# One-hot matrices on ScalarE, a fourth hot chunk, shifted quad pairs and a last tile on unused matmul places, in a DLRM tower

### What is the reference?

```python
# ids (2048, 40); tbl_f (1000, 1250, 12500 or 125000 rows, 32); L0_rec_W (780, 32, 32)
e = stack([tbl_f[ids[:, f]] for f in range(40)], axis=1)      # (2048, 40, 32)
I, J = triu_indices(40, k=1)                                  # 780 pairs
z = einsum('bke,kef,bkf->bk', e[:, I], W, e[:, J])            # (2048, 780)
h = concatenate([z, dense_ctx], axis=1)                       # (2048, 796)
h = maximum(h @ W_top1 + b_top1, 0)                           # 512
h = maximum(h @ W_top2 + b_top2, 0)                           # 256
y = h @ W_top3                                                # (2048, 1)
```

### What does the change do?

- Group 0 has four hot chunks in place of three; chunk 1 is now gathered in every group, and chunks 0, 2, 3 and 4 are the hot ones (group 3 still has two).
- Of the one-hot matrices for the hot chunks 4 to 8 of the list (groups 1 and 2), every second one is made by ScalarE: `Abs(row - id)`, and then `Relu(1 - that)`.
- The quads run as 0, (1, 2), (3, 4), ..., 199 in place of (0, 1), (2, 3), ...; diagonal quads sit at other places; the side work is laid out anew.
- The z tiles hold 8 quads each, and the last one 2. The 8 rows per unit of the last tile are copied by 16 small DMAs over four row bands, and for three of four output parts layer 1 multiplies them with four 32x32 matmuls in the places where a diagonal quad pairs a field with itself; those four matmuls of the quad are left out. This is done for groups 0 to 2.
- The dense inputs go into unused rows of three z tiles, by eight DMAs per group in place of one.
- Tables and spread ids are loaded into 128 partitions in place of 125, and one wait between loads at the start is gone.

```diff
-HOT = [3, 3, 3, 2]
+HOT = [4, 3, 3, 2]
-HOT_IDS = [0, 1, 3]
+HOT_IDS = [0, 2, 3, 4]
-ORDER = BY_SIZE[:2 * FPC] + BY_SIZE[3 * FPC:4 * FPC] + BY_SIZE[2 * FPC:3 * FPC] + BY_SIZE[4 * FPC:]
+ORDER = BY_SIZE[:FPC] + BY_SIZE[4 * FPC:5 * FPC] + BY_SIZE[FPC:4 * FPC] + BY_SIZE[5 * FPC:]
-QUADS = [(c, c_i) for c in range(CHUNKS) for c_i in list(range(c)) + [c] * (c % 2)]
+DIAGONAL_AT = {1: 1, 3: 2, 5: 0, 7: 0, 9: 9}
+QUADS = []
+for _c in range(CHUNKS):
+    _partners = list(range(_c))
+    if _c in DIAGONAL_AT:
+        _partners.insert(DIAGONAL_AT[_c], _c)
+    QUADS += [(_c, _c_i) for _c_i in _partners]
...
-    return 0 if q < FIRST_TILE else 1 + (q - FIRST_TILE) // 8
+    return q // TILE_QUADS
...
+ACT_FIRST, ACT_LAST = (4, 3), (8, 7)
+def on_act(h, kk):
+    return ACT_FIRST <= (h, kk) <= ACT_LAST and kk % 2 == 1
...
+RESTS = {}
+for _g in range(1, GROUPS):
+    for _m, _q in enumerate([q for q in range(N_QUADS) if is_diagonal(q)][1:4]):
+        RESTS[_g * N_QUADS + _q] = (_g - 1, _m)
+def layer1_tiles(g, m):
+    return Z_TILES - ((g, m) in RESTS.values())
...
+BEFORE += turn(0, 1)
+place(0, 0, hot_chunk(0, 2)[:2])
+place_pairs(0, 0, 2, hot_chunk(0, 2)[2:])
+place_pairs(0, 2, 2, hot_chunk(0, 3))
+place_pairs(0, 4, 5, hot_chunk(1, 0))
+place_pairs(0, 9, 4, hot_chunk(1, 1))
+place_pairs(0, 13, 5, hot_chunk(1, 2))
...
 def sums_first(n):
-    return (n - 1) % N_QUADS in TILE_ENDS or sum(step[0] != "turn" for step in SIDE[n]) < 2
+    return all(step[0] == "turn" for step in SIDE[n])
...
+ACT_BUILDS = [max(HOT_QUADS[_n - OH_SLOTS] // 2 * 2 + 3, HOT_QUADS[_n] - 6) if on_act(_h, _kk) else None
+              for _n, (_, _h, _kk) in enumerate(HOT_STEPS)]
...
-                sp.dma_start(idh[:HOT_P, h % IDH_SLOTS, :, :].rearrange("p f b -> p (f b)"),
-                             ids_half[h:h + 1, :].to_broadcast([HOT_P, FPC * B])).then_inc(s_idh[h % IDH_SLOTS], 16)
+                sp.dma_start(idh[:, h % IDH_SLOTS, :, :].rearrange("p f b -> p (f b)"),
+                             ids_half[h:h + 1, :].to_broadcast([P, FPC * B])).then_inc(s_idh[h % IDH_SLOTS], 16)
...
+            def spread_rest(g):
+                sp.wait_ge(s_z_out, (g + 1) * Z_TILES)
...
+                for r in range(FPC):
+                    for u in range(FPC):
+                        sp.dma_start(z_t[E * r + REST * u:E * r + REST * u + REST, SPREAD_SLOT, :],
+                                     z_t[E * u:E * u + REST, REST_SLOT, :]).then_inc(s_rest, 16)
...
             second_half_of_first_table()
-            sp.wait_ge(s_tab[0], 2 * 16)
...
+            def build(n):              # on ScalarE; the waits for ids and for a free slot stand ahead of it
+                for f, fields, slices in hot_runs(HOT_LIST[h][1], kk):
...
+                    act.activation(far[:HOT_P, f:f + fields, :], idh[:HOT_P, h % IDH_SLOTS, f:f + fields, :],
+                                   ACT.Abs, bias=row_no[:HOT_P, at:at + 1], scale=-1.0).then_inc(s_near, 1)
+                    act.wait_ge(s_near, made + 1)
+                    act.activation(onehot[:HOT_P, n % OH_SLOTS, f:f + fields, :], far[:HOT_P, f:f + fields, :],
+                                   ACT.Relu, bias=1.0, scale=-1.0).then_inc(s_hot_act, 1)
...
                 for h in range(len(HOT_STEPS)):
-                    if BUILD_QUADS[h] == n:
+                    if BUILD_QUADS[h] == n and not on_act(*HOT_STEPS[h][1:]):
                         build(h)
...
+                if n in RESTS:
+                    pe.wait_ge(s_rest, 16 * FPC * FPC * (RESTS[n][0] + 1))
+                    for r in range(FPC):
+                        m = RESTS[n][1]
+                        mm = pe.matmul(shared_ps[E * r:E * r + E, :], w1_rest_sb[E * r:E * r + E, E * m:E * m + E],
+                                       z_t[E * r:E * r + E, SPREAD_SLOT, :], start=False, stop=True)
+                    mm.then_inc(s_filled, 1)
                 if is_diagonal(q):
                     for r in range(FPC):
                         for s in range(FPC):
+                            if n in RESTS and r == s:
+                                continue
...
-            for n in range(0, ALL_QUADS, 2):
+            multiply(0)
+            for step in SIDE[0]:
+                side(step)
+            for n in range(1, ALL_QUADS, 2):
                 multiply(n)
...
-                if n >= 1 and sums_first(n):
+                if n == ALL_QUADS - 1 or sums_first(n):
                     add(n - 1)
                 for step in SIDE[n]:
                     side(step)
-                multiply(n + 1)
-                if n >= 1 and not sums_first(n):
-                    add(n - 1)
-                add(n)
-                for step in SIDE[n + 1]:
-                    side(step)
+                if n < ALL_QUADS - 1:
+                    multiply(n + 1)
+                    if not sums_first(n):
+                        add(n - 1)
+                    add(n)
+                    for step in SIDE[n + 1]:
+                        side(step)
```

More of the change, by code:

```diff
@@ L90, in z_pos @@
     return q - TILE_STARTS[z_tile(q)]
-assert FPC * FIRST_TILE <= DENSE_ROW
+DENSE_RUNS = [(z_tile(q), E * unit_of(q, s, s) + FPC * z_pos(q) + s)
+              for q in range(TILE_STARTS[-1]) if is_diagonal(q) for s in range(0, FPC, 2)]
+DENSE_TILES = sorted({t for t, _ in DENSE_RUNS})
+assert 2 * len(DENSE_RUNS) == DENSE
+REST = E // FPC
+REST_TILE = Z_TILES - 1
+assert FPC * (N_QUADS - TILE_STARTS[REST_TILE]) == REST
 SLOTS = 3
@@ L145, in table_at @@
     return sum(SLICES[:FPC * c + f])
+LATE_CHUNK = 3
+LATE_WORDS = (table_at(LATE_CHUNK + 1, 0) - table_at(LATE_CHUNK, 0)) * E
+assert HOT[0] == LATE_CHUNK + 1 and max(HOT[1:]) == LATE_CHUNK
 HOT_STEPS = [("hot", h, kk) for h, (g, c) in enumerate(HOT_LIST) for kk in range(hot_slices(c))]
@@ L153, in slice_no, with builds @@
     return sum(hot_slices(c) for _, c in HOT_LIST[:h]) + kk
-def builds(n):
-    return sum(len(hot_runs(HOT_LIST[h][1], kk)) for _, h, kk in HOT_STEPS[:n])
+ACT_FIRST, ACT_LAST = (4, 3), (8, 7)
+def on_act(h, kk):
+    return ACT_FIRST <= (h, kk) <= ACT_LAST and kk % 2 == 1
+def builds(n, act):
+    return sum(len(hot_runs(HOT_LIST[h][1], kk)) for _, h, kk in HOT_STEPS[:n] if on_act(h, kk) == act)
 def is_last(h, kk):
@@ L182 @@
 LAST = GROUPS - 1
-EARLY_TILES = {0: [3, 4, 4, 5], LAST: [4, 5, 5, 6]}
+EARLY_TILES = {0: [0, 0, 4, 5], LAST: [4, 4, 5, 5]}
 def early_tiles(g, m):
     return EARLY_TILES[g][m] if g in EARLY_TILES else 0
+RESTS = {}
[4 more added lines that the diff above has]
+    return Z_TILES - ((g, m) in RESTS.values())
 def layer1_steps(g, m):
-    return [("layer1", g, m, t) for t in range(early_tiles(g, m), Z_TILES)]
+    return [("layer1", g, m, t) for t in range(early_tiles(g, m), layer1_tiles(g, m))]
 def early_steps(g, m):
@@ L213, in z_slot, with place @@
 def z_slot(g, t):
-    return (g * Z_TILES + t) % Z_SLOTS
+    return REST_SLOT if t == REST_TILE else (g * REST_TILE + t) % REST_SLOT
 SIDE = [[] for _ in range(ALL_QUADS)]
 BEFORE = []
[L226 to L230, removed]
+def place(g, q, steps):
+    SIDE[g * N_QUADS + q] += steps
 def place_pairs(g, first, pairs, steps):
     for n, step in enumerate(steps):
-        SIDE[g * N_QUADS + 2 * (first + n * pairs // len(steps))].append(step)
+        SIDE[g * N_QUADS + 2 * (first + n * pairs // len(steps)) + 1].append(step)
@@ L269 @@
[L269 to L277, removed]
-    if HOT[_g] < 3:
[L279 to L315, removed]
@@ new lines @@
+N_BEFORE = len(BEFORE)
+BEFORE += turn(0, 1)
[5 more added lines that the diff above has]
+place_pairs(0, 13, 5, hot_chunk(1, 2))
+place_pairs(0, 18, 2, early_steps(0, 2))
+place_pairs(0, 21, 3, early_steps(0, 3))
+for _c, _q in [(5, 10), (6, 16), (7, 22), (8, 30), (9, 38)]:
+    place(0, _q, turn(0, _c))
+place_pairs(1, 0, 3, layer1_steps(0, 0))
+place_pairs(1, 3, 3, layer1_steps(0, 1))
@@ new lines @@
+place_pairs(1, 6, 5, hot_chunk(2, 0))
+place_pairs(1, 11, 1, layer1_steps(0, 2))
+place_pairs(1, 12, 1, layer1_steps(0, 3))
+place_pairs(1, 13, 2, layer2_steps(0, 0))
+place_pairs(1, 15, 2, layer2_steps(0, 1))
+place_pairs(1, 17, 1, [("layer3", 0)])
+place_pairs(1, 18, 4, hot_chunk(2, 1))
+place_pairs(1, 22, 3, hot_chunk(2, 2))
+place_pairs(2, 0, 3, layer1_steps(1, 0))
+place_pairs(2, 3, 3, layer1_steps(1, 1))
+place_pairs(2, 6, 3, hot_chunk(3, 0))
+place_pairs(2, 9, 3, layer1_steps(1, 2))
+place_pairs(2, 12, 3, layer1_steps(1, 3))
@@ new lines @@
+place_pairs(2, 15, 2, layer2_steps(1, 0))
+place_pairs(2, 17, 2, layer2_steps(1, 1))
+place_pairs(2, 19, 1, [("layer3", 1)])
+place_pairs(2, 20, 5, hot_chunk(3, 1))
+place_pairs(3, 0, 3, layer1_steps(2, 0))
+place_pairs(3, 3, 3, layer1_steps(2, 1))
+place_pairs(3, 6, 3, layer1_steps(2, 3))
+place_pairs(3, 9, 3, layer1_steps(2, 2))
+place_pairs(3, 12, 2, layer2_steps(2, 0))
+place_pairs(3, 14, 2, layer2_steps(2, 1))
+place_pairs(3, 16, 1, [("layer3", 2)])
+for _m in range(N_M1):
+    place_pairs(3, 17 + 2 * _m, 2, early_steps(3, _m))
```

(168 more changed lines are left out.)

88 lines of the change are left out of this document (34 added, 54 removed).

### What does the profiler show before the change?

The page is one execution under the profiler, slowest core; times in us unless marked ns, Lnnn a source line. Parts: engine busy times, 40 slices in busy tenths (PEclk is TensorE's granted clock), DMA queues, the critical chain, the costliest instruction groups (busy, mean ns, idle before and its releaser), DMA issues. The chain is left out here.

```text
span 670.7 us, 11800 instructions
## 1 busy us (share of the span) xinstructions
PE 627.0 (93%) x5140; PEld 186.9 (28%) x5140; DVE 561.4 (84%) x570; ACT 56.2 (8%) x85; POOL 454.5 (68%) x472
## 2 busy tenths in 40 slices
PE   9687889998989989999899999999989999999998
PEld 5222223221212222322223333222213232223333
DVE  5889898778788999989997899988897687787771
ACT  4200000000000000100000000001000000001002
POOL 6777777777777777777777777777777777750000
PEclk9989899999999999999999999999999999999999
DMA  4553212010001011100020000000010000000000
GB/s 124 176 179 123 50 36 44 14 15 14 14 15 17 13 22 36 44 14 14 15 46 15 14 14 13 13 15 14 14 15 16 15 14 15 13 12 0 1 1 0
DMA packets 18691, 20.74 MB, mean 31 GB/s; under 512 B 8303, under 2 KB 16175, under 8 KB 18384
## 3 DMA queue, kind: packets, MB, share of 16 engines
q0 software_dynamic: 14848, 7.63, 8.4%
q1 hardware_dynamic: 3646, 12.09, 5.3%
q10 hardware_dynamic: 146, 0.27, 0.1%
HBM read 19.91 MB, written 0.05 MB: 30 GB/s over the span
## 5 line engine op out<-in xcount | busy, mean ns | idle before, releaser
L579 POOL DMA_INDIRECT rows<-tables,ids_sb x464 | 453.6, 978 | 142.7 <-issue 141.1
L760 DVE TENSOR_TENSOR prod<-u_ps,e_t 128x1024 f32<-128x1024 f32 x400 | 470.3, 1217 | 85.6 <-PE u_ps L881 57.3
L881 PE MATMUL u_ps<-e_t,w_sb 32*128 32x512 f32 x1440 | 205.3, 639 | 31.8 <-DVE prod L760 21.5
L893 PE MATMUL z_ps<-prod,ones 128*32 128x512 f32 x1600 | 197.7, 600 | 0.0
L881 PEld LDWEIGHTS u_ps<-e_t,w_sb 32*128 32x128 f32 x1440 | 56.7, 183 | 170.0 <-DVE prod L760 115.2
L801 PE MATMUL shared_ps<-z_t,w_sb 128*128 128x512 f32 x210 | 103.6, 617 | 0.0
L893 PEld LDWEIGHTS z_ps<-prod,ones 128*32 128x32 f32 x1600 | 39.6, 108 | 142.3 <-DVE prod L760 82.9
L825 PE MATMUL shared_ps<-onehot,tab 125*32 125x512 bf16 x1074 | 72.0, 404 | 2.4 <-DVE onehot L715 1.7
L715 DVE TENSOR_SCALAR onehot<-idh,row_no 125x2048 bf16<-125x2048 f16 (+2 forms) x118 | 70.1, 631 | 0.0
L801 PEld LDWEIGHTS shared_ps<-z_t,w_sb 128*128 128x128 f32 x210 | 35.8, 189 | 65.3 <-issue 60.7
L825 PEld LDWEIGHTS shared_ps<-onehot,tab 125*32 125x32 bf16 x1074 | 28.2, 101 | 53.4 <-issue 27.7
(11 more groups left out here) (40 smaller groups left out, 71.7 us busy)
## 6 DMA issues: line engine op xcount, KB each, us to landing
rows<-tables,ids_sb POOLq DMA_INDIRECT x464, 2.4
idh<-ids_half SPq DMA_DIRECT2D x9, 500.0 KB
w_sb<-w SPq DMA_DIRECT2D x1, 1792.0 KB
w_sb<-w_int SPq DMA_DIRECT2D x1, 1152.0 KB, 9.8
w_sb<-w_int SPq DMA_DIRECT2D x1, 896.0 KB, 12.9
w_sb<-w_int SPq DMA_DIRECT2D x1, 640.0 KB, 8.7
z_t<-hot_tables SPq DMA_DIRECT2D x1, 531.2 KB
w_sb<-w SPq DMA_DIRECT2D x1, 512.0 KB
```

Of the source, the lines that this page charges most:

```text
L579: pool.indirect_dma_start(out=rows[:, slot, t, :], out_offset=None, in_=tables, in_offset=bass.IndirectOffsetOnAxis(ap=ids_sb[:, at:at + 1 ...
L760: dve.tensor_tensor(prod[:, n % PROD_SLOTS, 2 * half:2 * half + 2, :], u_ps[:, bank:bank + 2, :], e_i, ALU.mult).then_inc(s_prod, 1)
L881: mm = pe.matmul(u_ps[:, half_banks(n, r), :], w_sb[E * r:E * r + E, q * P:(q + 1) * P], e_t[E * r:E * r + E, e_slot(g, QUADS[q][0]), :], ...
L893: mm = pe.matmul(z_ps[E * unit:E * unit + E, :], ones[:, E - FPC - FPC * pos:2 * E - FPC - FPC * pos], prod[:, n % PROD_SLOTS, unit, :], s ...
```

### How fast was the old version?

| what | before |
|---|---|
| median of 3 runs | 673.43 us (672.31 to 673.84) |
| the profiled execution: time, span | 672.53 us, 670.7 us |
| TensorE matmuls busy | 627.0 us (93%) |
| VectorE busy | 561.4 us (84%) |
| ScalarE busy | 56.2 us (8%) |
| GpSimd busy | 454.5 us (68%) |
| mean granted TensorE clock | 0.995 |

### What was expected?

TensorE was taken to set the pace after the start. From 673.4 us, 3.6 us more matmul work (8.0 added, 4.4 removed), 5 us fewer product waits and 7 us from gathers gave 665 us, range 655 to 674 us.

### What happened to the run time?

New time over old: 0.9766, so faster.

| what | before | after |
|---|---|---|
| median | 672.87 us (4 runs) | 656.73 us (4 runs, 656.44 to 659.24) |
| ratio | | 0.9766 (0.9741 to 0.9791) |
| span of the profiled execution | 670.7 us | 654.5 us |
| TensorE busy / not busy | 627.0 / 43.7 us | 619.8 / 34.7 us |

A forecast was written before the change was run, and what follows sets the result against it.

The forecast's parts named there:

- The last tile: Layer 1 of the last z tile, on empty places of the diagonals: removes nine full matmuls at 0.49 us each, 4.4 us.
- the new pairing of the sums: Sums of two quads run behind each other in a new pairing: counted as zero.
- the gathers: One gathered chunk less puts GpSimd a chunk ahead: about 7 us of TensorE's 8.7 us of waits for turned rows go.
- That TensorE sets the pace: TensorE sets the pace after the start, VectorE is fuller only early: work taken from VectorE pays only early, matmuls nearly everywhere.
- VectorE's relief: Twenty one-hot matrices to ScalarE take about 15 us off VectorE; 5 us of TensorE's product waits go, gain in group 1.
- The fourth hot chunk's matmuls: Group 0: 120 more small matmuls on TensorE at 67 ns each, about 8.0 us more.
- The start: The first quad now needs a gathered chunk, but table loads come sooner: counted as zero.
- That ScalarE, in order, would hold up drains: Twenty matrices each delay a drain by half a microsecond; with a longer start, 687 us. Chance of slower 0.13.

### Why was the prediction right on the side and short on the size?

The forecast was 8.4 us faster (665 us), and the kernel became 16.1 us faster. The main cause of the measured outcome is that TensorE, which sets the pace, got less to do and fewer waits, by three parts of the change: the last tile of layer 1 runs in unused places of the diagonal quads, more sums of two quads run behind each other, and ScalarE takes twenty one-hot matrices from VectorE. With all three undone, the new kernel took 676.34 us in place of 656.73 us, 19.6 us more and 0.44% slower than the kernel before. So the rest of the change costs some 3 us by itself. In that kernel's trace, with quads dated by the start of their first product on VectorE, the late start is made up by quad 20 (106.3 us, as in the kernel before), and 2.6 us of the 3 lie behind the start of the last quad.

Two terms of the forecast's sum failed. The last tile was put at 4.4 us, about half of what it was worth, and the new pairing of the sums at nothing, without a reason. With both undone the kernel took 669.84 us, 13.1 us more, where the forecast had 4.4 us for them; that covers the 7.7 us by which it fell short. A third term, 7 us for the gathers, rested on a wait that had another cause. Point by point:

- **That TensorE sets the pace, with VectorE the fuller one only early: right.** Putting nine full matmuls back alone cost 8.4 us (665.11 us). Putting the one-hot matrices back on VectorE alone cost 6.5 us (663.20 us), all of it in groups 0 and 1.
- **The last tile, forecast as 4.4 us: the mechanism was right, the term mis-sized.** I took the 0.49 us of one matmul record as the price of one matmul, but an f32 matmul is two records here: nine fewer matmuls removed 18 records. From group to group one costs 0.85 us, so nine 7.7 us. With them put back alone the median rose by 8.4 us, and behind quad 10 TensorE was busy for 7.7 us more (567.58 against 559.92 us). The step that failed is the division by the number of records in place of the number of matmuls that the kernel issues. The diagonal quad with the last tile in its gaps takes 1.07 us, as without it. The Trainium skill, "TensorEngine Tiling (Array Packing)", section "Key Properties", says that different tiles of the array can load weights and multiply in parallel; the trace agrees.
- **The new pairing, counted as zero: wrong.** The rule for when the sums wait raised the pairs of quads whose sums run behind each other from 75 to 97. A pair takes 1.86 us and two single sums 2.00 us. Splitting 22 pairs in the new kernel cost 10.8 us alone and 4.7 us on top of the full last tile: TensorE was busy for some 3 us more, and its waits for products (what VectorE multiplies) rose from 17.3 to 23.3 us with the split alone. The rule put into the kernel before, where it makes 16 more pairs, brought 2.3 us. So its worth depends on what else TensorE has to do. Twelve of my 22 splits sit at pairs with two or more steps of side work, which the old rule leaves together, so how much of the 16.1 us the pairing brought is not shown closer than this; nor was the shift of the pairs by one quad undone alone. The Trainium skill, "TensorEngine Tiling (Array Packing)", section "Key Properties", says that changing the tiling mode drains TensorE. The sum switches to another shape of tile, and the 0.14 us per split fits that, though no run separates the drain from other costs of a switch.
- **VectorE's relief, forecast as 5 us: right within 1.5 us, but not in its place.** TensorE's waits for products were 17.3 us, and 23.6 us with the one-hot matrices back on VectorE. The forecast had the gain in group 1; with the matrices back on VectorE 4.3 of 5.5 us are lost by quad 30, in group 0.
- **The gathers, forecast as 7 us of TensorE's 8.7 us of waits for turned rows (gathered rows that VectorE has transposed): wrong in its mechanism.** In the kernel before VectorE never sat idle for gathered rows; it reached the transposes late because it was busy. The view of the transposes in the kernel before shows it, with nothing listed under the first question:

```profile
its engine sat idle before it (us, times) until:
who waited for it (us, times):
  PEld u_ps L881: 13.1, 6
  PE u_ps L881: 8.7, 5
```

  In the new kernel these five waits are gone, and one of 6.0 us at the first quad has come. With three hot chunks in group 0 it is the same (one wait, 6.2 us), so the fourth hot chunk is not what removed them; what did is not shown. The fourth hot chunk matters in another place. GpSimd needs about 1.3 us for one gather (990 ns busy and 0.30 us to the next) in the kernel after, and as much in the kernel before (978 ns and 0.30 us). When TensorE and VectorE became faster, GpSimd would have become the last in group 3, which gathers eight chunks. With three hot chunks the fast kernel took 667.30 us, and VectorE waited 6.6 us for rows between 440 and 600 us, and 6.0 us in group 0. In the kernel with the three parts undone, three hot chunks took 677.07 us against 676.34 us with four, which is within the spread of the runs. So no gain of this part by itself is shown; it keeps the others from being lost.
- **The fourth hot chunk's matmuls, forecast as 8.0 us: near.** They took 6.8 us.
- **The start, where the gathered chunk that the first quad needs and the earlier loads were counted as zero: late at first, then made up.** TensorE waits 6.0 us for that chunk, comes back at the lower clock (0.50 granted from 30 to 40 us), and the first product starts 3.2 us later than in the kernel before. At quad 10 the new kernel is 6.5 us behind. With chunk 4 gathered in place of hot the wait is as long (6.2 us), but at quad 10 that kernel is level with the kernel before (68.7 and 68.8 us). So what is left of the delay there comes with the fourth hot chunk's work and not with the wait alone. By quad 20 the new kernel is 3.0 us ahead.
- **That ScalarE, in order, would hold up drains (its copies out of PSUM): it did not.** Its two passes take 3.9 us per matrix (2000 and 1911 ns), where I had taken 3.7 us, yet TensorE waited only 1.4 us for ScalarE's drains into `e_t`, and none of its matmuls is listed as waiting for a z tile. The Trainium skill, "ScalarE: Activation LUTs", section "What ACT_TABLE_LOAD costs", gives about 1990 ns for 2048 elements with a bias from a column; the trace's 2000 ns agrees.

### What carries over to other kernels?

Count what a group's records stand for before dividing: compare the count with the instructions that the code issues. When one engine sets the pace, look at who comes next in each group: a part whose undoing cost 0.7 us in a slow kernel, within the spread of the runs, cost 10.6 us once the others were faster, and parts undone one by one (8.4, 6.5, 10.8 and 10.6 us) added up to more than twice the gain of 16.1 us. Where a wait names an engine, ask whether that engine was idle for its input or busy with other work.

### What did the runs show of the hardware?

After an idle gap of 6.01 us TensorE came back at the lower of its two clocks. The timeline of the kernel after at its first quad, and a window behind it:

```profile
29.93 2.09 PE L990 MATMUL u_ps<-e_t,w_sb 32*128 32x512 f32 x8 [6.01 <-DVE e_t L827]
```

```profile
30.00:40.00 10.00, 6.54 (x64) 1.62 (x64) 9.97 (x18) 2.74 (x3) 8.78 (x5) 0.50 0.06 8
```

The eight records took 2.09 us, and 1.14 us from 43.19 us on. The granted clock from 30 to 40 us is 0.50, which is the level of 1.2 GHz; from 520 to 560 us, where TensorE is busy for all 40.00 us, it is 1.00, the level of 2.4 GHz. The Trainium skill, "TensorE: Matmul & The Clock Gate", section "What's actually happening", lists 1.2 GHz for an idle array and 2.4 GHz for a busy one; the trace agrees, with 0.50 behind the gap and 1.00 in the full stretch.
